# Narrower strips for half of two batched products, and another order in a last layer

**Trace summary.** One profiled execution on the slowest core, in us unless ns is written; L12 is line 12 of the kernel. 1 busy time (PEld: TensorE's weight loads), 2 busy tenths in 40 slices (PEclk: granted clock), 3 DMA queues, 4 the chain that ended last, 5 costly groups with the idle time before them and its releaser, 6 DMA issues.

```text
span 105.8 us, 3691 instructions
## 1 busy us (share of the span) xinstructions
PE 97.3 (92%) x1554; PEld 86.3 (81%) x1554; DVE 74.7 (71%) x193; ACT 55.0 (52%) x150; POOL 67.0 (63%) x75
## 2 busy tenths in 40 slices
PE   3898999999999679999999999999992799999993
PEld 3765886888888579999988899899881699999991
DVE  2189999999999799981765786373189279471732
ACT  4053737965961960300794785331187489181631
POOL 2787777777777777777777777777777777000000
DMA  1899998994992159622222221222222222100000
GB/s 21 246 255 268 248 262 164 249 225 71 279 203 56 53 90 413 243 56 56 67 65 56 64 56 53 59 56 64 64 53 56 68 51 62 35 0 6 0 0 0
DMA packets 4872, 11.62 MB, mean 110 GB/s; under 512 B 2100, under 2 KB 2236, under 8 KB 4728
## 3 DMA queue, kind: packets, MB, share of 16 engines
q1 hardware_dynamic: 2680, 6.93, 22.8%
q0 software_dynamic: 2176, 4.46, 18.4%
HBM read 11.24 MB, written 0.00 MB: 106 GB/s over the span
## 4 chain that ended last, share of the span: by engine, by line
PE 70%; DVE 12%; DMA 5%; issue 4%; POOL 3%; ACT 3%; POOLq 1%; ACTq 0%
PE acc L502 14%; PE acc L455 13%; PE acc L592 12%; PE wide L547 6%; DVE onehot L743 6%; PE tp L515 6%; PE acc L630 5%; DVE low L760 5%; PE wide L582 4%; PE wide L566 3%; DMA rows<-in_tbl_dram,idx 3%; POOL rows L431 3%; DMA ids_int<-in_ids_picked_dram 2%; PE wide L445 2%; PE tp L592 2%
## 5 line engine op out<-in xcount | busy, mean ns | idle before, releaser
L431 POOL DMA_INDIRECT rows<-in_tbl_dram,idx x68 | 66.3, 974 | 21.7 <-issue 19.8
L455 PE MATMUL acc<-onehot,high 125*128 125x512 f32 x48 | 18.2, 400 | 0.5 <-DVE onehot L743 0.3
L455 PE MATMUL acc<-onehot,low 125*128 125x512 f32 x48 | 17.6, 393 | 0.1
L502 PE MATMUL acc<-onehot,high 125*128 125x256 f32 x64 | 16.7, 297 | 0.0
L743 DVE TENSOR_SCALAR onehot<-wanted,rownum 125x1024 fp32r<-125x1024 f32 x24 | 16.4, 750 | 0.0
L502 PE MATMUL acc<-onehot,low 125*128 125x256 f32 x64 | 15.7, 282 | 0.0
L899 ACT CAST high<-table 125x1024 fp32r<-125x1024 f32 x10 | 10.4, 1050 | 8.8 <-PE acc L455 7.4
L287 DVE COPY pairs<-wide 26x64 f32<-26x64 f32 x48 | 10.4, 216 | 5.9 <-PE wide L547 5.4
L592 PE MATMUL acc<-pairs,w_sb 128*128 128x128 f32 x112 | 14.0, 278 | 0.0
L515 PE MATMUL tp<-ident,rows 128*128 128x128 f32 x64 | 10.1, 277 | 3.5 <-DMA rows<-in_tbl_dram,idx 2.0
L592 PEld LDWEIGHTS acc<-pairs,w_sb 128*128 128x128 f32 x112 | 13.0, 192 | 0.1
(11 more groups left out here) (61 smaller groups left out, 109.0 us busy)
## 6 DMA issues: line engine op xcount, KB each, us to landing
table<-in_tbl_dram SPq DMA_DIRECT2D x10, 448.0 KB
rows<-in_tbl_dram,idx POOLq DMA_INDIRECT x68, 3.5
w_sb<-in_w_dram SPq DMA_DIRECT2D x1, 1024.0 KB, 5.3
table<-in_tbl_dram SPq DMA_DIRECT2D x10, 52.0 KB
w_sb<-in_w_dram SPq DMA_DIRECT2D x1, 512.0 KB, 6.5
pairs<-in_dense_dram SPq DMA_DIRECT2D x4, 8.0 KB
pairs<-stage SPq DMA_DIRECT2D x4, 8.0 KB
pairs<-stage SPq DMA_DIRECT2D x4, 10.5 KB
```

The lines of the kernel that those rows point to most:

```text
L431: pool.indirect_dma_start(row(c, t), None, gathered[t - K], bass.IndirectOffsetOnAxis(ap=idx[:, c, t - K:t - K + 1].bitcast(U32), axis=0), ...
L455: return nc.tensor.matmul(acc[:, pick_bank(p, t), :], part[:, p % 2, t, k, :], onehot[:, (HOT[p] + k) % HOTBUFS, t, :], start=start, stop= ...
L502: last = nc.tensor.matmul(acc[:, pick_bank(p, t), cols], part[:, p % 2, t, k, :], onehot[:, (HOT[p] + k) % HOTBUFS, t, cols], start=(k == ...
```

**Timings so far.**

| | before |
|---|---|
| median of 3 runs | 109.17 us |
| lowest and highest run | 107.6 and 109.41 us |
| the profiled execution's own time | 107.65 us |
| its span in the profile | 105.8 us |
| TensorE matmul (PE), weight load (PEld) busy | 97.3 us, 86.3 us |
| VectorE, ScalarE, GpSimd busy | 74.7 us, 55.0 us, 67.0 us |
| first to last product of the early part | 83.1 to 87.0 us |
| first to last product of the late part | 93.5 to 97.4 us |

**Computes.**

```python
e = stack([tbl_0[ids[:, 0]], ..., tbl_26[ids[:, 26]]], axis=1)   # 512 x 27 x 128
z = einsum('bnd,bmd->bnm', e, e)[:, i, j]                        # pairs i < j: 351 per sample
h = concatenate([z, dense_ctx], axis=1)                          # 512 x 367
h = maximum(h @ W_top1 + b_top1, 0)                              # 512 wide
h = maximum(h @ W_top2 + b_top2, 0)                              # 256 wide
y = h @ W_top3
```

**Change tried.** The first half of the late part and the first of the early part's three pieces are done with one sample to a strip: four matmuls of 26 (or 18) columns take the place of two of 64. The other half and the other two pieces are left as they were. The second layer of the last chunk goes through its two output blocks one after the other (`layer2_by_block`), where it went through its four input blocks and did both output blocks for each.

```diff
--- before.py
+++ after.py
@@ -345,6 +345,11 @@
             b0 = LASTC * P + 2 * (u * BLOCKS + g)
             return embT[:, b0:b0 + 2, a:b]
 
+        def one_sample(s, g, a, b):
+
+            b0 = LASTC * P + 2 * (s // 2 * BLOCKS + g) + s % 2
+            return embT[:, b0:b0 + 1, a:b].rearrange("d o t -> d (o t)")
+
         def late_out(copy, tiles, quadrants, strips):
 
             r0, r1 = tiles
@@ -562,6 +567,14 @@
                 g0, g1 = EARLY_PARTS[part]
                 columns = 2 * (LATE - 1)
                 for g in range(g0, g1):
+                    at = (g - g0) * columns
+                    if part == 0:
+                        for s in range(QUADS):
+                            last = nc.tensor.matmul(early_bank(part)[QUAD * s:QUAD * s + LATE - 1,
+                                                                     at + s % 2 * (LATE - 1):at + (s % 2 + 1) * (LATE - 1)],
+                                                    one_sample(s, g, 0, LATE - 1), one_sample(s, g, 1, LATE),
+                                                    start=True, stop=True)
+                        continue
                     for u in range(QUADS // 2):
                         last = nc.tensor.matmul(early_bank(part)[2 * QUAD * u:2 * QUAD * (u + 1),
                                                                  (g - g0) * columns:(g - g0 + 1) * columns],
@@ -578,6 +591,13 @@
                         pe.wait_ge(s_emb[e], (END + 1 - e) // 2)
                         pe.wait_ge(s_pairs[e], REGIONS * LASTC + 1)
                 for g in range(part * (BLOCKS // 2), (part + 1) * (BLOCKS // 2)):
+                    at = g * 2 * LATE_COLUMNS
+                    if part == 0:
+                        for s in range(QUADS):
+                            nc.tensor.matmul(wide[QUAD * s:QUAD * s + F - 1, 0,
+                                                  at + s % 2 * LATE_COLUMNS:at + (s % 2 + 1) * LATE_COLUMNS],
+                                             one_sample(s, g, 0, F - 1), one_sample(s, g, LATE, F), start=True, stop=True)
+                        continue
                     for u in range(QUADS // 2):
                         last = nc.tensor.matmul(wide[2 * QUAD * u:2 * QUAD * (u + 1), 0,
                                                      g * 2 * LATE_COLUMNS:(g + 1) * 2 * LATE_COLUMNS],
@@ -631,6 +651,18 @@
                                                 h1[:, c % 2, i, :], start=(n == 0), stop=(n == OB1 - 1))
                         if n == OB1 - 1:
                             last.then_inc(s_h2, 1)
+
+            def layer2_by_block(c):
+
+                order = h1_order(c)
+                for o in range(OB2):
+                    for n in range(OB1):
+                        pe.wait_ge(s_h1out[order[n] % 2], h1_left(c, order[n]))
+                        if n == 0 and o == 1:
+                            pe.wait_ge(s_h1out[order[1] % 2], h1_left(c, order[1]))
+                        last = nc.tensor.matmul(h2_bank(c, o), w2_sb[:, order[n], o * P:(o + 1) * P],
+                                                h1[:, c % 2, order[n], :], start=(n == 0), stop=(n == OB1 - 1))
+                    last.then_inc(s_h2, 1)
 
             def layer3(c):
                 for i in range(OB2):
@@ -730,7 +762,7 @@
                     pe.wait_ge(s_late[e], n + 1)
                 for o in h1_order(LASTC):
                     layer1_tiles(LASTC, o, range(r, r + 1))
-            layer2(LASTC)
+            layer2_by_block(LASTC)
             layer3(2)
             layer3(LASTC)
 
```

**Forecast.** The prediction took TensorE's program to bound the time from the late part on, with the last gather limiting the early gain. Its terms, 0.07 + 0.09 - 0.05, gave about 0.1 us faster: 108.9 us, range 107.4 to 109.6 us.

**Effect.** Change in run time: +4.5%.

The kernel became slower: 112.61 us in the median of five executions (112.15 to 116.38), against 109.17 us (107.6 to 109.41, five executions). The ratio is 1.0446, with a 95% interval from 1.0396 to 1.0497. One execution of the changed kernel, of 116.38 us, is left out of the ratio, as the comparisons here leave out those that stand well above a kernel's fastest.

The account below looks back on a forecast made before the run.

Parts of the forecast that it names:

- The sum of the prediction: Late gain 0.07 us plus early gain passing the gather 0.09 us minus second-layer loss 0.05 us: about 0.1 us faster.
- The early piece was to gain 0.1 to 0.5 us: Early part: 56 rows of 1.73 us become 112 narrower rows taking between 1.2 and 1.62 us.
- a price of at most 14.5 ns a row: Pace of the ordinary Gram products in strips of one sample, 3.7 us for 256 rows, applied to the narrow strips.
- "TensorE is never idle for long": From the late part to the end, what TensorE's program sheds was to end up in the time.
- The late half was to gain 0.07 us: Half of the late part: 64 rows of 1.92 us become 128 rows of 1.85 us.
- the rows that gave the price: The ordinary Gram products in strips of one sample, running at 14.5 ns a row.
- The last gather was to swallow the early gain: Landing estimated at 91.88 us, its transposes begin at 91.97 us; TensorE would wait there, so about 0.09 us passes.
- The second layer by output blocks was to lose 0 to 0.1 us: Last second layer: fourth input wanted at 101.9 us, not 102.6 us; ScalarE has it at 101.63 us, so nothing gained.
- The way in which the time was to end slower: One-sample strips not running four at a time: 128 and 112 rows at 30 ns cost 1.9 and 1.6 us more.

Follow-up runs that it names:

- the kernel with as many instructions ahead: The changed kernel with the narrow strips in the second of the early pieces and the first wide again; 110.3 us (109.08 to 111.91, four executions).
- 33 with 16 rows more ahead: The changed kernel with eight extra 128x128 matmuls, results unread, where TensorE idles ahead of the early part; 112.68 us (111.1 to 114.32, four executions).

**Why the prediction was wrong.**

The main cause of the measured slow-down is the first piece of the early part in narrow strips (one sample to a strip of 18 columns, where two samples shared one of 64), right behind TensorE's wait for a gather, and most of the loss shows as a lower clock. In the profiled execution of the changed kernel the clock stood at half from about 85.7 to 92.5 us, which stretched the wide pieces and a part of layer 1 from 4.18 to 7.33 us (3.15 us); the piece itself took 2.57 instead of 1.73 us (0.84 us); a gap in the late part gave the last 0.46 us. With the early part alone put back to wide strips the kernel took 109.35 us, no more than the old kernel on that chip (111.0 us), so the rest of the change does not carry the loss. With the narrow early piece alone in the old kernel it took 112.28 us on the same chip. With the wait ahead of it filled by matmuls that nobody reads, the narrow piece in the old kernel took 109.77 us, and the old kernel filled in the same way 108.36 us, both on another chip. What remains as the piece's own cost at full clock is 1.06 us, close to the 0.84 us of the trace.

How much the clock makes can be read at equal mean clock. The old kernel took 112.01 to 113.15 us in its four executions at 0.954, on two chips in later runs, and the changed kernel 112.6 and 112.61 us; at 0.969 the old kernel took 110.98 and 111.0 us and the changed one 112.15 us. At the same clock the change thus cost between nothing and 1.2 us, and the rest of the 3.4 us between the medians is that the changed kernel had the lower clock in all of its executions.

Point by point:

- The sum of the prediction counted every row at the full clock. The step that failed is this missing term: the low clock, put at nothing without a reason, measured 3.15 us. The profile before had a clock of 1.00 throughout, but it was one of the old kernel's better executions. Of 19 executions of the old kernel on one chip, 8 kept the clock at 1.000 (107.91 us in the mean), 9 had 0.984 (109.36 us) and two less (110.98 and 113.15 us); of seven on another chip, one kept it, and four had 0.969 or less (111.0 to 112.73 us). The five executions of the changed kernel had 0.969 to 0.925.
- The early piece was to gain 0.1 to 0.5 us by a price of at most 14.5 ns a row; this term had the wrong sign. The piece took 2.57 us, 23 ns a row, because its weight loads stood still four times for 0.21 to 0.27 us with nothing in the profile to wait for. Without these stops the price was near: as the second piece the same rows took 1.63 us. The wait ahead is not what makes the stops, as with the wait filled the piece took 2.55 us with four such stops; what makes them stays open.
- "TensorE is never idle for long" from the late part on did not hold: a gap of 0.93 us stood in the wide half of the late part, and was in no term. The late half was to gain 0.07 us. Its rows ran at 9.1 ns and not at 14.5: they have 26 weight columns like the rows that gave the price, but stream 8 columns and not 26, so the width of the strip is not all that sets the pace. Without the gap, with the early part wide, the late part took 3.14 us, 0.70 us less than before; so the term was mis-sized to the good side, and the gap took more than that.
- The last gather was to swallow the early gain. That can't be judged in the changed kernel, which comes there 4 us later.
- The second layer by output blocks was to lose 0 to 0.1 us. From the end of the late part to the last end it is 6.97 us in both kernels, so nothing was lost or gained.
- The way in which the time was to end slower, narrow strips that don't run four at a time, gave 112.7 us, close to the measured time, and was still wrong: 128 narrow rows in 1.17 us run beside one another. The right number came by luck.

Shown by runs: that the early piece carries the slow-down, that at the same mean clock the two kernels differ by 1.2 us at most, and that the gap in the late part moves with the number of instructions ahead of it. Not shown: that the narrow piece lowers the clock on every chip, as on the one where it ran alone in the old kernel the old kernel's own clock was as low in most executions; and that filling the wait keeps the clock from falling far. Argued only: why the narrow piece would hold the clock down longer. Narrow and wide strips differ in columns, in rows and in gaps, and no run here separates these. The clock's share also changes from one execution to the next, and with the place where the low stretch falls; 3.15 us is that of one.

**What to carry to other kernels.**

Before pricing a change in TensorE's work next to a wait, look at the clock and the times of several executions of the old kernel: a spread like 107.2 to 113.2 us with mean clocks from 1.000 to 0.954 says that the clock alone can move its time by more than the change is worth. Compare executions at the same mean clock, and count how many of each kernel fall to which. Thin work right behind a wait is worth trying elsewhere: with the narrow piece moved behind a wide one the kernel took 110.3 us, and with it in the first place 112.28 us, though the former had the late strips besides and the executions overlap. With more but shorter matmuls, look for gaps that no wait explains, as the 0.93 us in the late part here.

**What the runs showed of the hardware that had not been expected.**

- The gap without a releaser in the late part was 0.93 us behind 49 wide rows, 1.05 us behind 49 in the kernel with as many instructions ahead, and 1.50 us behind 33 with 16 rows more ahead. With 56 rows fewer ahead it would come behind the late part, and no gap shows there or in the late part. A transfer of the instruction queue of 0.02 MB began at 98.8 us in the changed kernel, 2.3 us ahead of the gap's end at 101.14 us, and in the two other traces with the gap such a transfer began 2.4 and 2.6 us ahead of its end (at 95.9 and 96.9 us). The Trainium skill, "Runtime: NRT & Kernel Launch", section Instruction fetch mechanics, says that the instructions are refilled in blocks of 16 KiB and that this is mostly hidden. The size agrees with the transfer. That the refill makes the gap is the likeliest reading, by which it was not hidden here; no run takes the refill away.
- The 112 narrow early rows took 1.63 us at half clock in the second place and 1.91 us at half clock in the first; at full clock in the first they took 2.57 us, and 2.55 us with the wait ahead filled. So neither the clock nor the wait explains their pace. At full clock in the first place 0.9 us of it were stops of the weight loads that the profile explains by nothing.
- The clock fell once while TensorE's records left no idle time at all: at about 98.5 us, behind 3.3 us of wide late strips with a busy time of 3.30 us. And it fell at 81.7 us behind 1.87 us without a matmul in one trace, while in the trace of the kernel before it stayed full behind 1.96 us.
